# Cross-attention scores: full-row products, one rotary tile per head, trailing parts placed by transfers

## The edit

The trailing part of the query latent's second chunk gets zeros in its last 64 rows, written once by GpSimd, and `short_chunk` multiplies all 128 rows. The rotary queries get one tile per head: ScalarE writes the leading part of both heads' bands to both tiles, GpSimd the trailing part to `qr_low`, and four transfers per step, issued by SyncE, put the trailing part of a head's own bands where its tile holds the other head's bands. A product of such a tile with the unmasked keys, whose rotary rows repeat in both bands, multiplies leading and trailing part at once; a second one takes the keys' trailing part. The masked key copies and `rows_of` go. SyncE's loads of the next pair's weights move into its loop over steps, behind those transfers.

```diff
@@ attention_output, VectorE
             def latent(p):
                 dve.wait_ge(q_hi, p + 1)
-                dve.tensor_tensor(columns(1, p), q_ps[:, :].rearrange("l (k t m) -> l k t m", k=QC, t=J),
-                                  columns(0, p).bitcast(F32), ALU.subtract).then_inc(q_ready, 1)
+                turned_q = q_ps[:, :].rearrange("l (k t m) -> l k t m", k=QC, t=J)
+                dve.tensor_tensor(columns(1, p)[:, 0], turned_q[:, 0], columns(0, p)[:, 0].bitcast(F32),
+                                  ALU.subtract)
+                dve.tensor_tensor(columns(1, p)[:HALF, 1], turned_q[:HALF, 1], columns(0, p)[:HALF, 1].bitcast(F32),
+                                  ALU.subtract).then_inc(q_ready, 1)
...
+        @block.gpsimd
+        def _(pool):
+            pool.memset(zeros[HALF:, :], 0.0).then_inc(zeros_ready, 1)
+            pool.wait_ge(zeros_ready, 1)
+            for c in range(CHUNKS):
+                pool.tensor_copy(qc[1][HALF:, 1, c * CHUNK:(c + 1) * CHUNK], zeros[HALF:, :]).then_inc(zeros_ready, 1)
...
@@ latents, ScalarE
-                for h in range(2):
-                    act.activation(T["kr"][0][:, 2 * c:2 * c + 2, h, :], r3(kr[:, :], KEYS), ACT.Copy,
-                                   scale=rows_of[:, h:h + 1]).then_inc(kr_hi, 1)
+                act.activation(T["kr"][0][:, 2 * c:2 * c + 2, :], r3(kr[:, :], KEYS), ACT.Copy).then_inc(kr_hi, 1)
...
@@ latents, VectorE
-                for h in range(2):
-                    dve.wait_ge(kr_hi, 2 * c + h + 1)
-                    dve.scalar_tensor_tensor(
-                        out=T["kr"][1][:, 2 * c:2 * c + 2, h, :], in0=r3(kr[:, :], KEYS),
-                        scalar=rows_of[:, h:h + 1], in1=T["kr"][0][:, 2 * c:2 * c + 2, h, :].bitcast(F32),
-                        op0=ALU.mult, op1=ALU.subtract).then_inc(kr_split, 1)
+                dve.wait_ge(kr_hi, c + 1)
+                dve.tensor_tensor(T["kr"][1][:, 2 * c:2 * c + 2, :], r3(kr[:, :], KEYS),
+                                  T["kr"][0][:, 2 * c:2 * c + 2, :].bitcast(F32), ALU.subtract).then_inc(kr_split, 1)
...
@@ cross_attention, SyncE
-            with sp.Fori(0, PAIRS - 1) as p:
-                sp.wait_ge(wr_split, p + 1)
-                sp.dma_start(raw_r[:, :, :], d["xwr"][p + 1]).then_inc(raw_r_loaded, 16)
-                sp.wait_ge(b_done, 2 * p + 2)
-                sp.dma_start(raw[:, :, :], d["xw"][p + 1]).then_inc(raw_loaded, 16)
+            def place_low(gc):
+
+                sp.wait_ge(qr_lo, gc + 1)
+                for h in range(2):
+                    for half in range(2):
+                        own, other = (64 * half + 32 * x for x in (h, 1 - h))
+                        sp.dma_start(qr[h][other:other + 32, :].bitcast(F32),
+                                     qr_low[own:own + 32, :].bitcast(F32)).then_inc(qr_ready, 16)
+
+            def step(g, p, c, nxt):
+                if nxt:
+                    place_low(g + 1)
+                if c == 1 and not is_at(p, PAIRS - 1):
+                    sp.wait_ge(wr_split, p + 1)
+                    sp.dma_start(raw_r[:, :, :], d["xwr"][p + 1]).then_inc(raw_r_loaded, 16)
+                    sp.wait_ge(b_done, 2 * p + 2)
+                    sp.dma_start(raw[:, :, :], d["xw"][p + 1]).then_inc(raw_loaded, 16)
+
+            place_low(0)
+            over_steps(sp, step)
...
@@ GpSimd
-                pool.wait_ge(qr_hi, gc + 1)
-                pool.tensor_tensor(qr[1][:, :], rot[:, :], qr[0][:, :].bitcast(F32),
-                                   ALU.subtract).then_inc(qr_ready, 1)
+                pool.wait_ge(qr_hi, 2 * gc + 2)
+                pool.tensor_tensor(qr_low[:, :], rot[:, :], qr[0][:, :].bitcast(F32),
+                                   ALU.subtract).then_inc(qr_lo, 1)
...
@@ ScalarE
-                act.activation(qr[0][:, :], rot[:, :], ACT.Copy).then_inc(qr_hi, 1)
+                for h in range(2):
+                    act.activation(qr[h][:, :], rot[:, :], ACT.Copy).then_inc(qr_hi, 1)
...
@@ TensorE
-                return pe.matmul(out[:, :], weight[:HALF], T["qc"][1][:HALF, 1, tok], start=False, stop=True)
+                return pe.matmul(out[:, :], weight, T["qc"][1][:, 1, tok], start=False, stop=True)
...
-                pe.wait_ge(qr_ready, g + 1)
+                pe.wait_ge(qr_ready, 64 * g + 64)
...
-                    mm3(pe, s_ps[t % 2][:, :], both(qr, ALL, tok),
-                        [x[:, seq].rearrange("p h k -> p (h k)") for x in T["kr"]], True, False)
                     for h in range(2):
-                        mm = mm3(pe, s_ps[t % 2][:, h * KEYS:(h + 1) * KEYS], both(qa, ALL, h, tok),
-                                 both(T["kvT"], ALL, slice(seq * KEYS, (seq + 1) * KEYS)), False, h == 1)
+                        scores = s_ps[t % 2][:, h * KEYS:(h + 1) * KEYS]
+                        for part in range(2):
+                            pe.matmul(scores, qr[h][:, tok], T["kr"][part][:, seq, :], start=(part == 0), stop=False)
+                        mm = mm3(pe, scores, both(qa, ALL, h, tok),
+                                 both(T["kvT"], ALL, slice(seq * KEYS, (seq + 1) * KEYS)), False, True)
                     mm.then_inc(s_done, 1)
```

More of the change, by code:

```diff
@@ L743, in attention_output @@
         xn = [sb(f"xn{i}", [P, D]) for i in range(2)]
+        zeros = sb("zeros", [P, CHUNK])
         xs = [sb("xs_" + n, [P, KD, J, 2, ROWS], F32R) for n in ("hi", "lo")]
@@ L760, in attention_output @@
         head_hi = sem("head_hi")
+        zeros_ready = sem("zeros_ready")
         head_split = sem("head_split")
@@ L1032, in latents @@
         away = sb("away", [P, TILES, KEYS])
-        rows_of = sb("rows_of", [P, 2])
         kv_ps, tok_ps, kr_ps = ([ctx.enter_context(nc.psum_tensor(f"k_{n}{i}", [P, 512], F32)) for i in range(2)]
@@ L1067, in _ @@
             sp.dma_start(ids_i[:, :], d["ids"]).then_inc(small_loaded, 16)
-            sp.dma_start(rows_of[:, :], d["rows_of"]).then_inc(small_loaded, 16)
             sp.dma_start(T["raw"][:, :, :], d["xw"][0]).then_inc(T["raw_loaded"], 16)
@@ L1087, in _ @@
             context(0)
-            act.wait_ge(small_loaded, 80)
+            act.wait_ge(small_loaded, 64)
             for c in range(CHUNKS):
@@ L1120, in _ @@
             context(0)
-            dve.wait_ge(small_loaded, 80)
+            dve.wait_ge(small_loaded, 64)
             dve.tensor_copy(ids[:, :], ids_i[:, :]).then_inc(ids_step, 1)
@@ L1224, in cross_attention @@
         qa = parts("qa", [P, 2, CHUNK])
-        qr = parts("qr", [P, CHUNK])
+        qr = [sb(f"qr{h}", [P, CHUNK], F32R) for h in range(2)]
+        qr_low = sb("qr_low", [P, CHUNK], F32R)
         rot = sb("rot", [P, CHUNK])
@@ L1248, in cross_attention @@
         qr_done, rot_done, rot_sum = sem("qr_done"), sem("rot_done"), sem("rot_sum")
-        qr_hi, qr_ready = sem("qr_hi"), sem("qr_ready")
+        qr_hi, qr_lo, qr_ready = sem("qr_hi"), sem("qr_lo"), sem("qr_ready")
         s_done, max_done, nb_done = sem("s_done"), sem("max_done"), sem("nb_done")
@@ L1384, in rotary @@
                 if not is_at(gc, 0):
-                    dve.wait_ge(qr_ready, gc)
+                    dve.wait_ge(qr_ready, 64 * gc)
                 rotate(dve, T, av_ps[0], rot, rot_swap).then_inc(rot_done, 1)
@@ L2144, in decoder_layer @@
                  "mask": sb("mask", [P, TILES, KEYS], BF16), "kvT": parts("kvT", [P, TOKENS]),
-                 "kv": parts("kv", [P, TILES, P]), "kr": parts("kr", [P, SEQS, 2, KEYS])}
+                 "kv": parts("kv", [P, TILES, P]), "kr": parts("kr", [P, SEQS, KEYS])}
             latents(nc, d, T, X, x1)
@@ L2190, in lay_out @@
     a["sin"] = np.concatenate([np.tile(-np.sin(ang), (2, 1)), np.tile(np.sin(ang), (2, 1))])
-    head_of_row = np.arange(P) // 32 % 2
-    a["rows_of"] = np.stack([head_of_row == 0, head_of_row == 1], 1).astype(np.float32)
     uq = filled(f["L0_xattn_W_uq"]).reshape(QC * P, PAIRS, 2, P).transpose(1, 3, 2, 0)
```

## What the kernel has to compute

```python
kv_c = kv @ W_kvc                      # 128 latent rows per key
q_c = q @ W_dq                         # 192 latent rows per query
q_nope = (q_c @ W_uq).reshape(b, lq, H, HD).transpose(0, 2, 1, 3)
q_rope = (q_c @ W_qr).reshape(b, lq, H, R).transpose(0, 2, 1, 3)
k_nope = (kv_c @ W_uk).reshape(b, lk, H, HD)
v = (kv_c @ W_uv).reshape(b, lk, H, HD)
k_rope = kv_c @ W_kr                   # one for all heads
q_rope = _rope(q_rope, lq)
k_rope = _rope(k_rope, lk)
scale = 1.0 / np.sqrt(HD + R).astype(np.float32)
scores = (jnp.einsum('bhqd,bkhd->bhqk', q_nope, k_nope) + jnp.einsum('bhqr,bkr->bhqk', q_rope, k_rope)) * scale
scores = jnp.where(good[:, None, :, :], scores, NEG)
attn = jax.nn.softmax(scores, axis=-1)
out = jnp.einsum('bhqk,bkhd->bqhd', attn, v).reshape(b, lq, H * HD)
return out @ W_o
```

## Baseline

| what | value |
|---|---|
| time, median of 3 runs | 2149.23 us |
| span of the profiled execution | 2146.4 us |
| TensorE busy, whole span | 1954.3 us (91%) |
| VectorE / ScalarE / GpSimd busy | 66% / 47% / 27% |
| TensorE busy from 1250 to 1500 us | 247.24 of 250 us, granted clock 1.00 |
| TensorE busy from 1600 to 1750 us | 148.16 of 150 us, granted clock 1.00 |
| VectorE busy from 1250 to 1500 us | 172.16 of 250 us |
| ScalarE / GpSimd busy from 1250 to 1500 us | 115.45 / 82.62 of 250 us |

### Its profile

How to read it: one execution, slowest core, us unless ns; L and a number is a source line. 1 busy time by engine, 2 the same in 40 slices (tenths; PEclk the granted TensorE clock), 3 DMA queues, 4 the chain that set the end, 5 groups by cost and what they waited for, 6 DMA issues and landing times. The chain is left out here.

```text
span 2146.4 us, 34006 instructions
## 1 busy us (share of the span) xinstructions
PE 1954.3 (91%) x11470; PEld 1645.5 (77%) x11470; DVE 1424.7 (66%) x3420; ACT 1006.0 (47%) x2390; POOL 571.2 (27%) x510
## 2 busy tenths in 40 slices
PE   4999999999999999979995699999999999936886
PEld 3999999999999999858884477777777777724664
DVE  6566666666666666566654567676667676664885
ACT  3454545454545454453333344444444444454763
POOL 0232323232323232200000133333333333202432
PEclk9999999999999999879997699999999999977998
DMA  4101010101010101034421200000000000020000
GB/s 178 50 21 50 20 49 20 49 20 49 20 49 20 49 20 59 20 128 158 149 89 41 81 23 20 2 20 22 2 20 2 22 20 0 1 98 1 21 25 35
DMA packets 33412, 92.25 MB, mean 43 GB/s; under 512 B 3024, under 2 KB 4688, under 8 KB 31568
## 3 DMA queue, kind: packets, MB, share of 16 engines
q1 hardware_dynamic: 33360, 91.58, 11.8%
HBM read 66.41 MB, written 25.17 MB: 43 GB/s over the span
## 5 line engine op out<-in xcount | busy, mean ns | idle before, releaser
L1307 POOL TENSOR_TENSOR head_raw<-head_raw,x_rr 128x512 f32<-128x512 f32 x128 | 133.4, 1042 | 307.5 <-DVE x_rr L1390 307.5
L1340 ACT ACTIVATE head_raw<-head_raw,x_nb 128x256 f32<-128x256 f32 x256 | 128.5, 503 | 96.1 <-DVE x_nb L1410 96.1
L48 PE MATMUL a_bank<-a_wv_hi,xT_hi 128*128 128x256 f32 x512 | 144.5, 282 | 0.0
L49 PE MATMUL a_bank<-a_wv_lo,xT_hi 128*128 128x256 f32 x512 | 142.8, 279 | 0.0
L50 PE MATMUL a_bank<-a_wv_hi,xT_lo 128*128 128x256 f32 x512 | 142.7, 279 | 0.0
L365 POOL TENSOR_TENSOR a_prob<-a_prob,a_rr 128x512 f32<-128x512 f32 x64 | 67.3, 1073 | 259.1 <-DVE a_rr L573 259.1
L1405 DVE CUSTOM_DVE_ANT_0 head_raw<-x_s,t_mask 128x256 f32<-128x256 f32 x256 | 98.5, 422 | 51.2 <-PE x_s L50 44.7
L452 ACT ACTIVATE a_e<-a_bank 128x256 f32<-128x256 f32 x128 | 49.2, 384 | 176.3 <-PE a_bank L50 173.1
L472 ACT ACTIVATE a_prob<-a_prob,a_nb 128x128 f32<-128x128 f32 x256 | 99.3, 391 | 68.9 <-DVE a_nb L566 68.9
L535 DVE TENSOR_TENSOR a_kT_lo<-a_bank,a_kT_hi 128x512 fp32r<-128x512 f32 x64 | 44.3, 692 | 128.9 <-ACT a_kT_hi L454 128.9
L454 ACT ACTIVATE a_v_hi<-a_bank 128x512 fp32r<-128x512 f32 x64 | 38.3, 598 | 174.1 <-PE a_bank L50 174.1
(11 more groups left out here) (327 smaller groups left out, 6710.0 us busy)
## 6 DMA issues: line engine op xcount, KB each, us to landing
attT<-a_att SPq DMA_DIRECT2D x32, 512.0 KB, 2.6
head_raw<-attT SPq DMA_DIRECT2D x16, 1024.0 KB, 6.8
head_raw<-in_xw SPq DMA_DIRECT2D x8, 1024.0 KB, 4.8
X<-in_x SPq DMA_DIRECT2D x4, 1024.0 KB, 8.5
raw_q<-in_wq SPq DMA_DIRECT2D x8, 512.0 KB, 3.7
raw_k<-in_wk SPq DMA_DIRECT2D x8, 512.0 KB, 4.5
raw_v<-in_wv SPq DMA_DIRECT2D x8, 512.0 KB, 5.4
X<-in_wo SPq DMA_DIRECT2D x1, 4096.0 KB, 13.6
```

The source lines that it names most:

```text
L48: pe.matmul(out, lh, rh, start=first, stop=False)
L49: pe.matmul(out, lh, rl, start=False, stop=False)
L1307: pool.tensor_tensor(prob[:, t], prob[:, t], rr[:, t, :].unsqueeze(2).to_broadcast([P, 2, KEYS]), ALU.mult).then_inc(p_ready, 1)
L1340: ins = act.activation(prob[:, t, h, :], prob[:, t, h, :], ACT.Exp, bias=nb[:, t, h:h + 1], scale=X_SCALE, accum_out=rs[:, t, h:h + 1])
```

## Timing with the edit

Faster: a run takes 1.8% less time than it did.

The changed kernel takes 2109.15 us (median of 4 runs, 2107.98 to 2110.91) against 2148.40 us (median of 4 runs of the kernel before, beside it). The ratio is 0.9822, 95% interval 0.9808 to 0.9836: faster by 39 us.

What follows compares the result with a forecast made beforehand. The prediction took TensorE's instruction stream, 99% busy, to set the time in cross-attention's 32 steps. Saving 67 us, less 16 us of waits and 1 us in the first step, gave about 50 us: 2098 us, range 2078 to 2128.

Steps and rivals of the forecast that it cites:

- What the stream saves: TensorE's stream in cross-attention: shorter rotary tiles and no 64-row products save about 2.1 us per step, 67 us over 32 steps.
- The 64-row term: Groups of five products ending in a 64-row one: 1.56 us becomes 1.15; three groups per step save up to 1.2 us.
- The scores: Rotary products of each token tile: three of 512 columns become four of 256, saving 0.92 us per step over four tiles.
- What comes back: Waits in each cross-attention step: about 0.3 us for transfers and 0.2 us for probability transposes, 16 us in all.
- The wait for the transfers: Ahead of the scores in each step: TensorE waits about 0.3 us for the trailing part.
- The need of the four transfers: On the rotary chain: four 64 KB transfers issued in a row take an estimated 2.5 to 3.5 us.
- The time left for them: On the rotary chain: of 4.4 us, ScalarE's second copy takes 0.6 and the shorter stream 0.9, leaving some 2.9 us.
- The stretch of the second transposes: At the probability transposes: 0.2 us more per step.
- The forecast's reason: VectorE waited only 0.24 us for the rotary product and cannot start much sooner; its transpose work also cannot move up.
- The first step: First cross-attention step: bare transfers cost about 3 us, shorter key preparation returns some 2 us; 1 us worse.
- The way to the other side: Four transfers taking 5.5 us make each step wait about 2.6 us; time near 2165 us; slower had chance 0.08.

## Review

### Why the prediction was right, and which terms were off

The main cause of the 39 us is the shorter instruction stream of TensorE, which was 99% busy in cross-attention. The larger half is the products of 64 rows: with these alone widened to 128 rows the kernel took 2119.68 us against 2147.66, 28.0 us less. The smaller half is one 512-column product less per token tile: with the rotary tiles and their transfers alone, the 64-row products kept, it took 2133.48 us, 14.2 us less. The forecast named this cause and gave 2098 us with a range of 2078 to 2128; 2109.15 us were measured. The direction and the mechanism were right; three sizes were off, and two of the errors cancelled by luck. 39 us are 1.8% of the time: with 2% as the bar between faster and the same, this outcome is the same time, to which the forecast gave 0.05, and its 0.87 for faster rested on sizes that were too large.

- **What the stream saves: forecast 2.1 us per step, measured 1.9.** The 64-row term was right. Each group of five products with a 64-row one at its end was put at 0.41 us too long, 1.2 us per step; over thirty steps the phase of the projected and rotary queries fell by 34.2 us and the first transposes and the weight folding behind them by 2.1, together 1.21 per step. The weight loads show how the 64-row form costs: before, the load engine stood still 0.36 us ahead of it and 0.24 us ahead of the next full load, and after the change the loads follow every 0.23 us. The Trainium skill, "TensorEngine Tiling (Array Packing)", section Key Properties, says that changing the tiling mode drains TensorE. This trace agrees: two changes of form per product cost 0.40 us together (1.21 over three).
- **The scores were the term of the saving that was mis-sized: forecast 0.92 us per step, measured 0.68.** The forecast took one 512-column product of 0.23 us off each tile. Nine products that took 1.40 us together became ten of 0.12 us each, so 0.20 us per tile, 0.80 per step, is what there was to have; the rest went at the first product behind a wait, which stands 0.21 us ahead of the next and not 0.12. That happens once at the start of the step, when the transfers come late (without the transfers the scores lost another 1.7 us over thirty steps), and once in the middle.
- **What comes back: forecast 0.5 us per step, measured 0.6.** The wait for the transfers was forecast at 0.3 us per step and measured at 7.8 us over thirty, 0.26 per step; with the transfers left out all of it was gone and the kernel took 2095.36 us. That this size came out is luck. The need of the four transfers was put at 2.5 to 3.5 us; it is 3.9 us from the first issue to the scores. The time left for them was put at 2.9 us; with the transfers left out, the trailing part was ready 3.6 to 3.7 us before the scores. Both were too low by 0.7 to 0.9 us, so the errors cancelled. There was more time than forecast because VectorE moved up by 0.5 us and not by 0.24 alone (it starts the rotation 0.6 us behind TensorE's product, 0.04 before, where 0.9 was forecast), and because TensorE itself is held up at the transposes and outputs. The stretch of the second transposes was put at 0.2 us per step and measured at 8.5 us over thirty, 0.28; the outputs, which the forecast left out, took 2.4 us more. The forecast's reason held: VectorE works in order and cannot move up by all of TensorE's 1.0 us. With one of its three rotation operations left out the second transposes were back at their old length and the kernel took 2089.21 us.
- **The first step: forecast 1 us worse, measured 1.6 us better in the profiled executions.** Its scores started at 1214.24 us instead of 1215.84, although the bare transfers took 4.1 us there (1210.16 to 1214.24) and not 3. The rotary keys were ready 3.2 us sooner (1194.86 against 1198.02), and the first queries and rotary products took 5.3 us at a mean granted clock of 0.68 where they took 8.3 at 0.50, which the forecast did not count. How much of this is the change is not shown: with the same code ahead of it, the time at which the keys are ready differs by up to 2.2 us between the kernels run here.
- **The way to the other side did not come.** It needed 5.5 us for four transfers; they took 3.8 to the last landing.

In sum, 2.1 less 0.5 us per step was forecast, 1.6; 38.14 us over thirty steps, 1.27, was measured. The two halves alone give 40.6 us over thirty steps and together 38.1: they hardly interfere, and most of the difference is the transfers' wait, 5.4 us with the rotary tiles alone and 7.8 with both.

### What to carry to other kernels

A product on 64 rows was not cheaper here, with full-row products on both sides of it, but dearer than a full-row one by 0.40 us; padding with zeros that are written once was worth 28 us, and was by far the simpler half. When the bounding engine's stream gets shorter, ask of every in-order chain that feeds it how long it waited for that engine, directly or behind another: here TensorE delivered 1.0 us earlier after the start of the queries, VectorE, which had waited 0.24 us just ahead of the rotation, moved up by 0.5, and the chain's slack shrank by the rest. Count a run of transfers from the first issue to the last landing, with the spacing of the issues, and not by the landing time of one.

### What the runs showed of the hardware

- Four transfers of 64 KB from tile to tile, issued in a row by one queue, started about 0.63 us apart (median; one issue takes 0.59), and each landed 2.0 us after its own issue (median; 1.9 to 2.8): 3.8 us from the first issue to the last landing as a rule, 3.9 in the first step, 4.5 in the second. The scores followed 0.12 us behind the last landing. The Trainium skill, "DMA: Bandwidth & Descriptors", section Anatomy of one DMA, puts the fixed cost of a transfer at about 2.0 us, on another issuing path; the median of 2.0 us for 64 KB here agrees, and the spacing of the issues nearly doubles it.
- Among other products at the full granted clock a 512-column product costs 0.23 us and a 256-column one 0.12: short products are nearly as good as long ones of the same columns as long as their weights load ahead. Behind a wait the first 256-column one stands 0.21 us ahead of the next, as its weights could not load ahead: their load starts with the product (1455.11 and 1455.12 us).
